# A transformer layer on one core: the last value tile in quarters within step two, and the first stack loads on a wait for half of the heads

### What is the reference?

```python
xq, xk, xv = (x @ w.T for w in (wq, wk, wv))        # then rotary on xq, xk
scores = einsum('bqhd,bkhd->bhqk', xq, xk) * hd ** -0.5
probs = softmax(where(causal, scores, -1e30))
x = layernorm(x + einsum('bhqk,bkhd->bqhd', probs, xv).reshape(B, T, C) @ wo.T)
nx = x * rsqrt(mean(x * x) + eps) * ln_w
x = layernorm(x + (silu(nx @ gate.T) * (nx @ up.T)) @ down.T)
```

### Which lines change?

The wait ahead of the loads of stacks 0 and 1 names the even groups alone. Of the 24 early maxima units each comes one place later: place a of group 1 in block 2 goes, place a of group 3 in block 3 comes. The last value tile is computed in four quarters at the first four "p" places of step two, where it was two halves behind the first two "s" places. ScalarE takes the last rotated group behind four exponentials of step zero's pair and the last value tile behind eight (two and four before). The join of pair 1's maxima follows its last unit at once.

```diff
-LEAD = {NBLK - 2: ("", "abcd", "abcd", "abcd"), NBLK - 1: ("abcd", "abcd", "abcd", "")}
+LEAD = {NBLK - 2: ("", "bcd", "abcd", "abcd"), NBLK - 1: ("abcd", "abcd", "abcd", "a")}
...
-            def all_stored(blocks):
+            def all_stored(blocks, halves=range(2)):
-                for r in range(2):
+                for r in halves:
                     sp.wait_ge(qk_stored[r], 1 + 16 * 3 * 2 * blocks)
...
                 if tb == NBLK - 2:
-                    all_stored(SEQ // BLK)
+                    all_stored(SEQ // BLK, (0,))
                     load(0, 0)
                     load(1, 1)
...
                 if isinstance(t, int) and t == 0:
-                    exps(t, range(0, 2))
+                    exps(t, range(0, COPY_AT // 2))
                     rotated_hi(NBLK - 1, 3)
-                    exps(t, range(2, 4))
+                    exps(t, range(COPY_AT // 2, COPY_AT))
                     v_out(NBLK - 1, ST - 1, o_ps)
-                    exps(t, range(4, UNITS))
                 else:
                     exps(t, range(0, COPY_AT))
                     output(t, j)
-                    exps(t, range(COPY_AT, UNITS))
+                exps(t, range(COPY_AT, UNITS))
...
                     led[0] += 1
+                    if led[0] == LEAD_STEPS * EVENTS:
+                        join(LEAD_STEPS - 1)
...
                     lead(places[places.count("a"):])
-                    if led[0] == LEAD_STEPS * EVENTS and places:
-                        join(LEAD_STEPS - 1)
...
                         st_scores_of(before, before, own)
-                        if t == LEAD_STEPS and own < 2:
-                            project_v(NBLK // 2 - 1, 1, ST - 1, range(own * 2, own * 2 + 2), o_ps)
...
                         elif before >= 1:
                             values(before - 1, before - 1, group + PV_STEP - PV_LATE)
+                        else:
+                            project_v(NBLK // 2 - 1, 1, ST - 1, (group,), o_ps)
                         group += 1
```

### What did one profiled run look like?

One profiled execution on the slowest core, in us unless ns is written; L12 is line 12 of the kernel. 1 busy time (PEld: TensorE's weight loads), 2 busy tenths in 40 slices (PEclk: granted clock), 3 DMA queues, 4 the chain that ended last, 5 costly groups with the idle time before them and its releaser, 6 DMA issues.

```text
span 1124.4 us, 22584 instructions
## 1 busy us (share of the span) xinstructions
PE 1095.0 (97%) x8224; PEld 752.2 (67%) x8224; DVE 775.4 (69%) x1867; ACT 511.8 (46%) x917; POOL 130.3 (12%) x231
## 2 busy tenths in 40 slices
PE   6998999999999999999999999999999999999996
PEld 5785664455555555555555888878888788878885
DVE  5555776799999999999963556556565665556344
ACT  5131124677777777777757331323223231322220
POOL 2441230000000101301211001000010001000001
PEclk9998995799999999999999999999999999999999
DMA  6775573365554446545404200102001110001001
GB/s 241 244 262 118 181 206 98 92 149 146 143 118 89 90 85 157 115 83 125 115 15 155 68 19 1 34 24 94 0 1 57 38 56 1 1 1 38 0 0 38
DMA packets 60312, 98.22 MB, mean 87 GB/s; under 512 B 9536, under 2 KB 26432, under 8 KB 60224
## 3 DMA queue, kind: packets, MB, share of 16 engines
q1 hardware_dynamic: 60224, 97.02, 32.4%
HBM read 58.46 MB, written 38.01 MB: 86 GB/s over the span
## 4 chain that ended last, share of the span: by engine, by line
PE 91%; DVE 3%; DMA 2%; ACT 1%; issue 1%; POOL 0%; SPq 0%; POOLq 0%; ACTq 0%; DVEq 0%
PE psum L1259 52%; PE psum L1359 16%; PE psum L1311 11%; PE psum L1325 9%; PE psum L1334 2%; PE psum L1465 1%; DMA qk_parts<-rot_hi 1%; ACT probs L832 1%; DMA qk_parts<-rot_lo 1%; DMA x_raw<-xT 1%; DVE res L1156 1%; DVE x_lo L940 0%; DMA k_st<-qk_parts 0%; POOL rot_lo L614 0%; ACT rot_hi L806 0%
## 5 line engine op out<-in xcount | busy, mean ns | idle before, releaser
L832 ACT ACTIVATE probs<-psum 128x512 f32<-128x512 f32 x576 | 312.7, 595 | 114.7 <-PE psum L1334 59.6
L999 DVE CUSTOM_DVE_ANT_0 psum<-psum,later 128x128 f32<-128x128 f32 (+3 forms) x512 | 239.0, 519 | 54.2 <-PE psum L1311 51.6
L1359 PE MATMUL psum<-probs,v_pair 128*32 128x256 f32 (+1 forms) x2816 | 205.2, 362 | 0.5 <-ACT o_sb L844 0.5
L1311 PE MATMUL psum<-k_st,q_st 48*128 48x512 f32 (+3 forms) x768 | 162.4, 440 | 5.0 <-DMA k_st<-qk_parts 4.4
L995 DVE TENSOR_REDUCE row_max<-psum 128x2 f32<-128x1024 f32 x128 | 152.9, 1215 | 10.2 <-PE psum L1311 9.2
L1325 PE MATMUL psum<-q_st,k_st 50*128 50x512 f32 (+3 forms) x768 | 147.6, 402 | 2.9 <-ACT probs L832 2.6
L1139 DVE TENSOR_TENSOR hid<-psum,hid 128x512 f32<-128x512 f32 x56 | 38.7, 691 | 151.9 <-PE psum L1259 151.8
L1311 PEld LDWEIGHTS psum<-k_st,q_st 48*128 48x128 f32 x768 | 71.9, 191 | 100.8 <-issue 56.1
L890 ACT ACTIVATE hid<-psum 128x512 f32<-128x512 f32 x56 | 33.5, 599 | 207.9 <-PE psum L1259 189.9
L1359 PEld LDWEIGHTS psum<-probs,v_pair 128*32 128x32 f32 x2816 | 68.4, 110 | 53.9 <-issue 21.0
L1325 PEld LDWEIGHTS psum<-q_st,k_st 50*128 50x128 f32 x768 | 75.4, 193 | 35.9 <-ACT probs L832 25.9
(11 more groups left out here) (119 smaller groups left out, 1574.5 us busy)
## 6 DMA issues: line engine op xcount, KB each, us to landing
qk_parts<-rot_hi SPq DMA_DIRECT2D x32, 512.0 KB, 5.2
q_st<-qk_parts SPq DMA_DIRECT2D x64, 192.0 KB, 5.1
k_st<-qk_parts SPq DMA_DIRECT2D x64, 192.0 KB, 5.7
qk_parts<-rot_lo SPq DMA_DIRECT2D x16, 512.0 KB, 5.8
attn_raw<-o_sb SPq DMA_DIRECT2D x64, 128.0 KB, 2.5
q_st<-m_turn SPq DMA_DIRECT2D x256, 2.0 KB
res<-x SPq DMA_DIRECT2D x4, 1024.0 KB, 6.1
recip<-sum_recip SPq DMA_DIRECT2D x16, 256.0 KB
```

Source lines behind the costliest of these rows:

```text
L832: nc.scalar.activation(probs[:, n, :], st_ps[n % ST_RING], ACT.Exp, scale=SCALE)\
L999: ins = nc.vector.tensor_tensor_reduce(src[:, h, 0:w], src[:, h, 0:w], later[:, BLK - w:], 1.0, 2 * MASKED, ALU.add, ALU.max, own[:, c, h, ...
L1311: mm = nc.tensor.matmul(to[:, h, 0:w], q_st[s][rows, qb * P:(qb + 1) * P], k_st[s][rows, c * BLK:c * BLK + w], start=True, stop=True)
L1359: mm = nc.tensor.matmul(o_ps[rows:rows + 2 * HD, cols:cols + count * P].rearrange("r (q x) -> r q x", x=P), v_pair[j % 2][:, kb, h, :], we ...
```

### How long did it take before?

| | before |
|---|---|
| time, median of 3 runs | 1116.49 us |
| lowest and highest run | 1112.76, 1121.39 us |
| profiled execution, its own time | 1126.21 us |
| profiled execution, span | 1124.4 us |
| mean granted TensorE clock, share of full | 0.977 |
| TensorE (PE) busy | 1095.0 us, 97% |
| VectorE (DVE) busy | 775.4 us, 69% |
| ScalarE (ACT) busy | 511.8 us, 46% |
| PE's share of the chain that ended last | 91% |

### What happened to the run time?

Run time went down by 1.1%.

The changed kernel takes 1102.62 us (median of 6 runs, 1101.87 to 1102.92). The kernel before, with the runs that stood ahead of the prediction, takes 1117.93 us (6 runs, 1112.76 to 1125.62). The ratio is 0.9887, with a 95% interval of 0.9856 to 0.9917: faster by 1.1%. The medians alone give 0.986. The spread went with the time: 1.05 us over six runs, where it was 12.9 us.

What follows compares the result with a forecast made beforehand. TensorE was taken to set the time at two places, the first stack loads and step two: 1116.5 - 6.4 - 1 - 7 = 1102 us, or 1109 us if the clock falls; predicted 1103 us, range 1098 to 1112 us.

Steps and rivals of the forecast that it cites:

- TensorE's wait for the first stack loads: At the first maxima unit: 4.42 us idle and 2.0 us lost to slow matmuls would go, 6.4 us together.
- The clock in step two: In step two, quarters fill the sparse stretch so the granted clock holds: 7 us of the median, chance 6 in 10.
- Idle time filled in step two: In step two's sparse stretch, the quarters of the value tile fill idle time: about 1 us.
- how early the first loads come: At the first stack loads: issued at about 79 us with odd groups out of the wait, landing at 87 to 88 us.
- The way to the other side: In step two: weighted values wait for the later value-tile copy, the clock still falls, 17 us not 7, about 1119 us.

Runs made afterwards that it cites:

- The early part alone: Kernel before with only the loads' wait for half of the heads, the maxima units one place later and the join; step two as before: 1110.35 us.

### Why was the prediction right, and where a step of it was not?

**The main cause.** The change is worth 15.3 us (1117.93 to 1102.62 us), and more than half of it is TensorE's granted clock in step two and the step after it. Before, the clock fell from full (2.4 GHz) to half (1.2 GHz) behind a stretch of 4.3 us in which TensorE was busy for 3.3, and stayed there for 40 us in the profiled execution. It fell in nearly all executions: 39 of 43 have a mean clock below 0.994, and the kernel with the step-two part alone (the value tile in quarters, and ScalarE's new order), where the only fall left is the one at the early wait, shows 0.994 to 0.996. With the quarters in that stretch TensorE is busy in all of it and the clock stays at 1.00. With the step-two part alone the kernel took 1108.65 us, and the clock held in step two in six of six executions. That the filling is the cause is shown by two more kernels. The kernel before with six matmuls added in the same stretch, whose result nothing uses, took 1109.88 us against 1118.48, and the clock held there in nine of nine. With the value tile moved back to two halves, and everything else of the change kept, the median rose to 1110.11 us and the clock fell in seven of ten.

**The sum.** Predicted were 1103 us; 1102.62 were measured, and the terms came out as follows.

- TensorE's wait for the first stack loads (4.42 us) and the slow matmuls behind it, predicted at 6.4 us: right. The traces show 6.7 us less between the same matmuls, and the medians 6.0 us (1108.65 us with the step-two part alone, 1102.62 with both). The early part alone took 8.1 us off the kernel before (1118.48 to 1110.35 us), but there the clock also held in step two in three of ten.
- The clock in step two, predicted at 7 us of the median, with a chance of 6 in 10 that it holds: it held in every run of the changed kernel, and was worth about 8.5 us (1117.93 - 1108.65 = 9.3 us for the step-two part, less 0.8 us for idle time; 9.0 us against 1118.48, the median of the runs beside it). The step was right, the term a little too small, because it was worked out from the three runs known then (1116.49 us); the same kernel's median over six runs is 1117.93 us. The sum was not hurt by it: the 7 us are what lies between that median and the profiled execution without its loss (1126.2 - 17 = 1109 us), so the median cancels, and a higher one would have made the term larger by as much. That the clock would hold was a guess at 6 in 10.
- Idle time filled in step two, predicted at 1 us: 0.8 us, read at full clock in both forms (9.09 us with halves and 8.28 us with quarters, up to the first weighted values).

**The step that failed** is how early the first loads come. The prediction had them issued at about 79 us, right behind the last store, and landed at 87 to 88 us, once only half of the heads are waited for. But the stores that this wait still names had not landed by then: SyncE waited for them another 0.8 us in the changed kernel, whose first load is issued at 81.17 us, and another 2.2 us with the units at their old places, where it is issued at 81.74 us (0.4 us of this is a later start of the whole stretch). In the latter trace TensorE waited 3.13 us and began its first unit at 90.23 us. From the first issue to the unit lie 8.5 us there, as predicted (79 to 87 or 88 us); it is the issue that was put too early. Counted from the same matmul, against the kernel before, the load is issued 3.5 us earlier and the unit starts 1.3 us earlier.

So the earlier load by itself left part of the cost: with the units at their old places the median was 1105.29 us, and the trace read here is the longest of those ten executions, 1107.94 us. The later place covers all of it: with the old wait for all heads and the units one place later, the kernel took 1102.53 us, the same as with both. The later place puts 12 matmuls, 2.7 us, ahead of the first unit, and in the trace of that kernel the 0.95 us of waiting that is left brought no fall of the clock, where 3.13 us did. The sum did not depend on which of the two edits does it, so the error did not show in the time.

Why 3.5 us became 1.3 was not tried by itself. Loads and stores are on one hardware queue in the profile's page, and from the first issue to the unit it takes 8.5 us where it took 6.3 us before. The Trainium skill, "DMA: Bandwidth & Descriptors", section "Queues, rings and completion order", says that on each DMA engine descriptors are consumed in ring order. Loads that wait their turn behind unfinished stores would agree with that and with the 2.2 us; no run here moved the stores away.

**The way to the other side** that the prediction named, that the first weighted values wait for the later copy of the value tile, did not come: in the changed kernel the copy ends at 163.92 + 0.59 = 164.51 us and the weighted values start at 164.86 us, behind a score matmul, with no idle time.

**The clock.** The traces show two levels, 0.50 and 1.00, and a fall behind a wait (4.42 us) as well as behind a stretch that is only sparse (waits of 0.40 and 0.52 us among short matmuls). The Trainium skill, "TensorE: Matmul & The Clock Gate", section "HAM oscillation — how this bites in real kernels", tells of falls behind waits for a transfer. The section behind it there, "A second HAM failure mode: psum-queue depth-cycling", tells of short idle times between groups of matmuls that do the same. Falls behind both kinds are seen here (4.42 us, and 0.40 with 0.52 us); but where that page of the Trainium skill tells of a clock that swings back and forth, here it stayed low for 40 us with TensorE busy in all of them.

Open: what decides, in an execution with the sparse stretch, whether the clock falls and when it comes back. With the early part alone, and with the changed kernel's value tile moved back to halves, it held in 3 of 10 executions each; the mean clocks of the rest, 0.979 to 0.993, differ, so it did not stay low equally long. Open too is what in the filling holds the clock: the quarters and the six added matmuls both took the waits away and brought products of 128 rows into the stretch, and the two were not tried apart.

### What carries over to other kernels?

A sparse stretch on TensorE can cost far more than its idle time: here a stretch with 0.9 us of waits, worth 0.8 us when filled at full clock, went with a fall of the clock that cost some 8 us at the median and 17 us in the profiled execution. Read the granted clock of the stages behind such a place, and look at the spread of the runs: a kernel whose times spread by 1% with nothing else changing may be one whose clock falls in some executions, and the test is cheap, a few matmuls that nothing uses. When a load comes too late, putting work ahead of its first use can do more than a shorter wait ahead of its issue: here 12 matmuls did all of it, and the shorter wait by itself a part. Before a wait is shortened, read when the transfers that it still names land.

### What did the runs show of the hardware that was not expected?

- The fall is not a fixed property of the program. The kernel before ran, with the same instructions, at mean clocks from 0.974 to 0.996, and its time followed: about 1126 us at 0.977, 1118 us at 0.985, 1110 us at 0.994.
- Full use of TensorE did not bring the clock back soon. Behind the early wait it rose after 4.5 us, nearly all products of 128 rows, and in two other kernels that keep such a wait after 5.0 us (the step-two part alone) and 6.5 us (the units at their old places); in step two of the kernel before it stayed at 0.50 for 39.8 us, in which TensorE was busy all of the time with score, mask and value matmuls. Which of the differences between the two stages matters was not tried.
- More work can take less time: six added matmuls of 128x512 lengthened their own stretch by 0.3 us and shortened the next two by 17 us in the profiled executions.
- A load whose wait names half of the stores was issued 3.5 us earlier, and the unit that needs it began 1.3 us earlier: 8.5 us from the first issue to the unit, where it was 6.3 us.
